# A graph layer on eight cores: five deferred tiles, the second scaling on VectorE, an undivided third layer

## The edit

`DEFER` goes from 4 to 5: the second branch's products of one more tile are taken out of the main loop and placed, with two others, ahead of layer 0. `scale_second` (128x256 from PSUM, twice) moves from ScalarE to VectorE, ahead of VectorE's `relu(1)`. The orders of the relus on both engines are changed, and one row tile's relu of the second branch's layer 1 goes over to ScalarE and another to VectorE. On TensorE `layer(2, 1)` moves ahead of `row_tile_layer(0, 2)` and `row_tile_layer(1, 2)`.

```diff
--- before.py
+++ after.py
@@ -30,7 +30,7 @@
     X_ON_DVE, POOL_COLS = 8, 128
 
 
-    DEFER = 4
+    DEFER = 5
     SMALL_AT = 10
     EPS_AT, RES_AT, MEANS_AT = 20, 10, 13
     X0, A0, H2 = 0, 2 * D, 2 * D + HW
@@ -227,11 +227,6 @@
                 nc.scalar.activation(h[:, half, :], ps_ax[0][:, half * HW:(half + 1) * HW], ACT.Copy,
                                      scale=two_eps[:, 0:1]).then_inc(h_ready[half], 1)
 
-            def scale_second(half):
-
-                nc.scalar.activation(g[:, half * HT:(half + 1) * HT, :], ps_ax[1][:, half * HW:(half + 1) * HW], ACT.Copy,
-                                     scale=two_eps[:, 1:2]).then_inc(g_scaled, 1)
-
             def relu(l):
 
                 act.wait_ge(z_done[0], l + 1)
@@ -267,17 +262,13 @@
             relu(0)
             relu_hi(0)
             round_h(1)
-
-            act.wait_ge(ax_done[1], 1)
-            scale_second(0)
-            scale_second(1)
             relu(1)
+            relu_hi(1)
             row_tile_relu(0, 0)
-            relu_hi(1)
             row_tile_relu(2, 0)
             round_h(2)
             row_tile_relu(0, 1)
-            row_tile_relu(2, 1)
+            row_tile_relu(1, 1)
             relu(2)
             row_tile_relu(0, 2)
             row_tile_relu(2, 2)
@@ -341,6 +332,11 @@
                 dve.wait_ge(z_done[1], l + 1)
                 nc.vector.tensor_scalar(h[:, 1, :], ps_z[1][:, 0:HW], bias(0, l), 0.0,
                                         ALU.add, ALU.max).then_inc(h_ready[1], 1)
+
+            def scale_second(half):
+
+                nc.vector.tensor_scalar(g[:, half * HT:(half + 1) * HT, :], ps_ax[1][:, half * HW:(half + 1) * HW],
+                                        two_eps[:, 1:2], None, ALU.mult).then_inc(g_scaled, 1)
 
             def row_tile_relu(q, l):
 
@@ -414,18 +410,19 @@
             relu(0)
             h_low(0, 1)
             h_low(1, 1)
+            dve.wait_ge(ax_done[1], 1)
+            scale_second(0)
+            scale_second(1)
             relu(1)
             row_tile_relu(1, 0)
             row_tile_relu(3, 0)
             h_low(0, 2)
-            row_tile_relu(1, 1)
             h_low(1, 2)
+            row_tile_relu(2, 1)
             row_tile_relu(3, 1)
+            relu(2)
             row_tile_relu(1, 2)
-
-            dve.wait_ge(g_scaled, 2)
             centred_to_psum(3)
-            relu(2)
             dve.wait_ge(x_cen_ready, 1)
             sum_rows(0)
             sum_rows(1)
@@ -535,8 +532,8 @@
                 last = tile_products(t, (0,), stop=t == TILES - 1)
             last.then_inc(ax_done[0], 1)
 
-            tile_products(TILES - 4, (1,))
-            tile_products(TILES - 3, (1,))
+            for t in range(TILES - DEFER, TILES - 2):
+                tile_products(t, (1,))
             layer(0, 0)
             layer(0, 1)
             tile_products(TILES - 2, (1,))
@@ -547,9 +544,9 @@
                 for q in range(CT):
                     row_tile_layer(q, l)
             layer(2, 0)
+            layer(2, 1)
             row_tile_layer(0, 2)
             row_tile_layer(1, 2)
-            layer(2, 1)
             for t in (0, 1):
                 merge_first(t)
             for t in (0, 1):
```

## The computation

```python
def conv(x, a, eps, W, b):
    ax = a @ x
    h = ax + (1.0 + eps[0]) * ax
    for i in range(3):
        h = relu(h @ W[i].T + b[i])
    return h

out1 = conv(x,  adj, eps1, W1, b1)
out2 = conv(x2, adj, eps2, W2, b2)
merged = concatenate((out1, out2), axis=1) @ Wm.T + bm
result = layernorm(x + merged, axis=-1)     # (x - mean) / sqrt(var + 1e-5)
```

## The kernel as it stood

| quantity | value |
|---|---|
| median of 3 runs | 64.69 us (64.34 to 65.24) |
| profiled execution, its own time | 64.55 us |
| span in the profile, over the cores | 62.2 to 62.8 us |
| PE busy | 57.3 us (91%), 255 matmuls |
| VectorE (DVE) busy | 46.3 us (74%) |
| ScalarE (ACT) busy | 36.2 us (58%) |
| share of PE in the chain that ended last | 71% |
| granted TensorE clock, over the cores | 0.991 to 1.000 |
| mean of one 128x512 product on PE | 389 to 408 ns |

### Its profile

How to read it: one execution, slowest core, us unless ns; L and a number is a source line. 1 busy time by engine, 2 the same in 40 slices (tenths; PEclk the granted TensorE clock), 3 DMA queues, 4 the chain that set the end, 5 groups by cost and what they waited for, 6 DMA issues and landing times.

```text
span 62.7 us, 845 instructions; the slowest of 8 cores (62.2 to 62.8 us)
## 1 busy us (share of the span) xinstructions
PE 57.3 (91%) x255; PEld 44.3 (71%) x255; DVE 46.3 (74%) x115; ACT 36.2 (58%) x83; POOL 8.0 (13%) x17
## 2 busy tenths in 40 slices
PE   5969999989999999999999999999999899999600
PEld 1313478576888888888888888888888588999500
DVE  0002687498999899589999799996699575878750
ACT  5402033333696974469966579986590857981840
POOL 1012355222300700000009100000000000000000
PEclk9999999999999999999999999999999999999999
DMA  0599999899999999999999999999400000000013
GB/s 0 165 233 263 251 316 300 235 306 324 355 269 369 357 349 308 288 326 305 284 341 347 327 300 353 348 301 318 175 17 0 0 0 0 10 0 0 0 63 105
DMA packets 5620, 13.49 MB, mean 215 GB/s; under 512 B 624, under 2 KB 1520, under 8 KB 5616
## 3 DMA queue, kind: packets, MB, share of 16 engines
q1 hardware_dynamic: 5616, 13.44, 69.2%
HBM read 13.18 MB, written 0.26 MB: 214 GB/s over the span
## 4 chain that ended last, share of the span: by engine, by line
PE 71%; DMA 15%; DVE 3%; SPq 3%; ACT 2%; issue 1%; DVEq 0%; ACTq 0%
PE ps_ax L462 59%; DMA raw<-in_full 15%; PE ps_g L497 3%; SPq L157 3%; PE ps_z L486 2%; PE ps_ax L497 1%; PE ps_z L487 1%; PE ps_z L488 1%; ACT hi L218 1%; DVE y_out L448 1%; ACT h_first L227 1%; PE ps_ax L511 1%; DVE h_lo L336 1%; ACT y_out L300 1%; PE ps_z L511 1%
## 5 line engine op out<-in xcount | busy, mean ns | idle before, releaser
L218 ACT ACTIVATE hi<-raw 128x512 fp32r<-128x512 f32 (+1 forms) x31 | 18.5, 596 | 10.5 <-DMA raw<-in_full 10.5
L322 DVE TENSOR_TENSOR lo<-raw,hi 128x512 fp32r<-128x512 f32 x31 | 22.0, 708 | 0.6
L462 PE MATMUL ps_ax<-hi 128*128 128x512 f32 x62 | 20.9, 408 | 0.3 <-ACT hi L218 0.3
L462 PE MATMUL ps_ax<-hi,lo 128*128 128x512 f32 x62 | 19.8, 390 | 0.0
L462 PE MATMUL ps_ax<-lo,hi 128*128 128x512 f32 x62 | 19.7, 389 | 0.0
L316 DVE TENSOR_TENSOR lo<-raw,hi 128x256 fp32r<-128x256 f32 x31 | 14.2, 457 | 2.5 <-ACT hi L216 2.2
L462 PEld LDWEIGHTS ps_ax<-hi 128*128 128x128 f32 x62 | 11.8, 192 | 4.1 <-issue 1.0
L216 ACT ACTIVATE hi<-raw 128x256 fp32r<-128x256 f32 x24 | 10.0, 418 | 7.8 <-DMA raw<-in_full 7.5
L462 PEld LDWEIGHTS ps_ax<-lo,hi 128*128 128x128 f32 x62 | 11.6, 188 | 2.5
L462 PEld LDWEIGHTS ps_ax<-hi,lo 128*128 128x128 f32 x62 | 11.6, 188 | 2.5
L312 DVE CAST hi<-raw 128x256 fp32r<-128x256 f32 x7 | 2.2, 320 | 7.0 <-DMA raw<-in_full 7.0
(11 more groups left out here) (66 smaller groups left out, 37.7 us busy)
## 6 DMA issues: line engine op xcount, KB each, us to landing
raw<-in_full SPq DMA_DIRECT2D x31, 384.0 KB, 11.0
par<-in_params SPq DMA_DIRECT2D x2, 192.0 KB, 9.6
raw<-in_first SPq DMA_DIRECT2D x1, 256.0 KB, 7.9
out<-y_out SPq DMA_DIRECT2D x2, 128.0 KB, 1.7
raw<-in_second SPq DMA_DIRECT2D x1, 128.0 KB, 9.9
par<-in_params SPq DMA_DIRECT2D x1, 128.0 KB, 9.1
par<-in_params SPq DMA_DIRECT2D x1, 68.0 KB, 11.6
```

The costliest lines, as they stand in the source:

```text
L218: nc.scalar.activation(hi[:, s, cols], raw[:, r, cols], ACT.Copy).then_inc(hi_ready, 1)
L322: nc.vector.tensor_tensor(lo[:, s, A0:], raw[:, r, A0:], hi[:, s, A0:].bitcast(F32), ALU.subtract).then_inc(lo_ready, 1)
L462: return nc.tensor.matmul(ps_ax[b][:], x_part[:, s, x], adj_part[:, s, A0:], start=False, stop=stop)
```

## Forecast, written ahead of the run

It took TensorE to bound the kernel where the change acts, nearly gapless but for one hole ahead of layer 0. Terms 0.38 + 0.05, some 0.4 us off 64.69, gave 64.3 us, range 63.8 to 64.8.

## Measured

The kernel now needs 0.57% less time.

The kernel after takes 64.44 us (median of 20 runs) against 64.82 us of before in the same comparison. The ratio is 0.9943 with a 95% interval of 0.9924 to 0.9962. That is 0.37 us less (64.82 x 0.0057; 0.25 to 0.49 by the interval).

What follows compares the result with a forecast made beforehand.

Steps and rivals of the forecast that it cites:

- The hole itself: TensorE ahead of layer 0: could start at 49.50 us but starts at 49.88, waiting for h_lo; closing gains 0.38 us.
- That the data would allow it: End of the first branch's sum, 0.68 us earlier: last product at 47.23 us, last lo there at 47.10, just sufficing.
- VectorE's cast only 0.47 us sooner: VectorE ahead of layer 0: free 0.47 us before its cast, so cast and h_lo come about that much earlier; 0.38 needed.
- The move of the scaling and the relu orders: Second sum's scaling, 0.84 us for two halves, goes to VectorE, which had waited then; ScalarE reaches relu(1) sooner.
- The feared delay behind VectorE's longer list: Strongest counter-case: VectorE's scaling, relu(1) and two row-tile relus delay g_scaled; TensorE waits over 0.4 us longer, about 65.0 us.
- the 0.2 us by which its relu of layer 1 was to be late: VectorE's relu(1) comes perhaps 0.2 us late against the shifted chain, but row-tile products cover that.
- The undivided third layer: VectorE's last relu, started at 56.59 us, comes about 0.9 us sooner; merge products still wait for row-tile relus.
- 0.05 us of gain for this stretch: Third layer to merge: gain counted for the undivided third layer, 0.05 us.

## Review

### Why the prediction was right, and which steps missed

The prediction said 64.3 us and 0.4 us less; the kernel takes 64.44 us, 0.37 us less (0.25 to 0.49). The direction and the main cause were right. That the sum comes so close is luck in part: a gain of 0.19 us that it left out and a loss of the same size that it did not see cancelled. "Tail" below is the time from the last held-back product ahead of layer 0 to ScalarE's last scaling of the output, the median over the cores, and a distance is always one between two starts; the tail was 10.57 us before and is 10.14 us after.

**The main cause is the fifth held-back tile**, the one tile more whose second-branch products TensorE does behind the end of the first branch's sum. It closes the hole in TensorE's stream ahead of the first small layer. Made alone, it took the kernel to 64.21 us, ratio 0.9916 (0.9883 to 0.995), with a tail of 10.00 us. Everything else without it took 64.86 us, ratio 1.0029 (1.0 to 1.0059), with a tail of 10.71 us.

**The hole itself: right.** The prediction took it as 0.38 us. In before the layer starts 0.60 us behind the last held-back product, where products stand 0.23 us apart; after the change it is 0.22 to 0.23 us on all cores. TensorE's work was only put in another order: three products moved from ahead of the end of the first branch's sum to behind it, so ScalarE's scaling and VectorE's split of `h` ran under them. The distance from ScalarE's scaling to the layer grew from 1.48 to 1.78 us, by 0.30 us, while 0.68 us of products went in between; the difference is the hole.

**That the data would allow it: right, but VectorE was no limit.** The last `lo` had to be ready for a sum that ends earlier. From its end to ScalarE's first scaling, the median over the cores went from 1.49 to 1.29 us, the shortest being 0.84 us. The prediction expected VectorE's cast only 0.47 us sooner, as VectorE had been idle for 0.47 us ahead of it. Measured against the last held-back product it came 0.68 us sooner (1.05 us ahead of it in place of 0.37 us, median over the cores), as much as ScalarE's scaling did; how far the data lead differs from core to core and run to run.

**What was missed in front: 0.19 us more gained.** The prediction counted only the wait ahead of layer 0. In before, layer 0 was also stretched inside, 0.90 us for six matmuls, as its second half waited for the second `h_lo` and each half began slowly. With five tiles it takes 0.71 us. The distance from layer 0 to layer 1 fell from 2.30 to 2.11 us, with the fifth tile alone too.

**The move of the scaling and the relu orders: right in sign, and small.** The feared delay behind VectorE's longer list did not come, nor the 0.2 us by which its relu of layer 1 was to be late: it starts 0.16 us behind the first row-tile product (52.26 against 52.10), in before 0.17 us (53.15 against 52.98). The distance from that product to the third layer fell from 2.01 to 1.91 us, by 0.10 us. With the scaling put back on ScalarE in the kernel after, it was 2.18 us: the new relu order pays only with the move. That kernel took 64.71 us, ratio 1.0004 (0.9972 to 1.0035), tail 10.38 us.

**The undivided third layer: wrong.** The prediction had VectorE's last relu of the first branch come about 0.9 us sooner, said that the merge products still wait for the row tiles' relus, and counted 0.05 us of gain for this stretch. It took that wait as unchanged, and it grew. The relu of VectorE did come sooner: it starts 0.28 us ahead of the first merge product (54.99 against 55.27) in place of 0.35 us behind it. But nothing had waited for it: the product that reads it started at 57.69 in before, 0.62 us behind its end at 57.07. Row tile 0 of the second branch now comes behind both halves of the layer, its relu ends 0.31 us behind the start of the first merge product in place of 0.12 us, and the second merge product must wait for that relu, whose PSUM bank it writes. That costs 0.21 us in the tail. With the third layer divided again, in the kernel after, the distance from the first merge product to the end statistics went from 2.58 to 2.37 us, its value of before, and the kernel took 64.14 us, ratio 0.9914 (0.9882 to 0.9946).

The sum by the pieces of the tail: 0.38 and 0.19 us gained in front, 0.10 us at the row tiles, 0.21 us lost at the merge, and 0.03 us lost in small shifts: 0.43 us. Clocked were 0.37 us. The prediction had 0.38 and 0.05 us: behind layer 1 it counted 0.05 us gained, where the tail loses 0.14 us.

### What to carry to other kernels

Where one engine's fixed list sets the end, look for holes in it and move independent work of the same engine into them; work that was already there costs nothing there, and the end of what the others wait for comes sooner. When an order changes, don't ask only which result comes earlier: follow each piece that moves back to the one that waits for it, the reuse of a PSUM bank included. A change of several parts that gives a small gain may hold a larger one: here the fifth tile alone (10.00 us), and the change without its undivided third layer (9.93 us), each had a shorter tail than the whole (10.14 us). And where a difference is smaller than the spread of the spans over the cores, compare distances between the starts of the same instructions.

### What the runs showed of the hardware

A matmul that TensorE had to wait for costs more than the wait. Behind a matmul that had waited, the next 256-column one started 0.19 us later (49.88 to 50.07, and 50.36 to 50.55 in before), where it is 0.12 us in an unbroken row (49.16 to 49.28 in after). So each of the two waits in layer 0 cost 0.07 us beside itself; with 0.06 us of waiting between the halves (50.18 to 50.36, where 0.12 us is usual) that is the 0.19 us by which the layer was stretched, within rounding. The granted clock was 1.00 from 48 to 52 us on that core in both kernels, so it isn't the clock.

The weight loads (PEld) show more. First the load of the second half of layer 0 in before, then the same load in after, then the second half of layer 1 in after:

```profile
50.33 0.19 PEld L486 LDWEIGHTS ps_z<-h_hi,w_hi 128*128 128x128 f32 x1
...
49.40 0.19 PEld L483 LDWEIGHTS ps_z<-h_hi,w_hi 128*128 128x128 f32 x1
...
51.59 0.19 PEld L483 LDWEIGHTS ps_z<-h_hi,w_hi 128*128 128x128 f32 x1
51.62 0.36 PE L483 MATMUL ps_z<-h_hi,w_hi 128*128 128x256 f32 x1
51.81 0.28 PE L484 MATMUL ps_z<-h_hi,w_lo 128*128 128x256 f32 x1
```

In an unbroken row the load starts 0.12 us ahead of its matmul (49.40 to 49.52), behind a wait only 0.03 us ahead (50.33 to 50.36). In layer 1 of after the load is as late (51.59 to 51.62), and the next matmul again comes 0.19 us later (51.62 to 51.81), although the first one started on time, 0.12 us behind its predecessor at 51.50. So a late weight load goes with the 0.07 us even where no gap between starts can be seen. Which of the two causes them, the load or the matmul itself, no run takes apart. The Trainium skill's page "TensorE: Matmul & The Clock Gate", section "Part 2: What happens when you issue a matmul", says that a matmul on its own pays for its draining, while in a stream this overlaps with the filling of the next. Whether the 0.07 us have to do with that, no run here shows.

Cores also agree far better inside than in their spans. Over the eight cores the spans of after differ by 1.3 us, the tail by 0.04 us.
